# Windowed attention: outputs made feature by feature, probabilities normalised before their transposition

**Profiler page.** One profiled execution on the slowest core, in us unless ns is written; L12 is line 12 of the kernel. 1 busy time (PEld: TensorE's weight loads), 2 busy tenths in 40 slices (PEclk: granted clock), 3 DMA queues, 4 the chain that ended last, 5 costly groups with the idle time before them and its releaser, 6 DMA issues.

```text
span 3984.3 us, 166527 instructions
## 1 busy us (share of the span) xinstructions
PE 3702.1 (93%) x68864; PEld 2421.5 (61%) x68864; DVE 2896.7 (73%) x4240; ACT 2819.8 (71%) x4583; POOL 2597.3 (65%) x1946
## 2 busy tenths in 40 slices
PE   6998968999999999999999999999999999999997
PEld 2444425666666666666666666666666666666664
DVE  5666636777777777777778778777677777777875
ACT  3666646777777777777777777777677777777774
POOL 3212117777787777777777877777767777767672
PEclk7999978999999999999999999999999999999998
DMA  0000015555555555555555555555555555555553
GB/s 31 2 3 3 3 46 172 168 162 152 165 169 157 166 155 158 156 163 168 155 162 154 169 159 166 158 157 171 150 165 157 159 156 172 161 156 169 155 153 102
DMA packets 371436, 548.41 MB, mean 138 GB/s; under 512 B 57697, under 2 KB 268257, under 8 KB 370273
## 3 DMA queue, kind: packets, MB, share of 16 engines
q1 hardware_dynamic: 370272, 537.37, 47.1%
q10 hardware_dynamic: 384, 0.00, 0.0%
HBM read 21.50 MB, written 4.19 MB: 6 GB/s over the span
## 4 chain that ended last, share of the span: by engine, by line
PE 52%; DVE 10%; ACT 7%; issue 5%; DMA 5%; SPq 4%; POOL 2%; DVEq 0%; POOLq 0%; ACTq 0%
PE s_psum L1399 7%; PE ov_psum L1429 5%; PE ow_psum L1452 5%; PE ov_psum L1378 5%; PE t_psum L1440 4%; DVE qk_t L1594 3%; PE qk_psum L1491 3%; PE t_psum L1411 3%; SPq L998 3%; PE qk_psum L1502 3%; PE qk_psum L1343 2%; PE qk_psum L1345 2%; PE qk_psum L1344 2%; PE s_psum L1481 2%; DMA swapped<-xn 2%
## 5 line engine op out<-in xcount | busy, mean ns | idle before, releaser
L1117 POOL TENSOR_TENSOR swapped<-swapped,rope 128x512 f32<-128x512 f32 x768 | 1129.4, 1491 | 833.0 <-DMA swapped<-xn 822.7
L1594 DVE SCALAR_TENSOR_TENSOR qk_t<-norms,z 128x1024 f32<-128x1024 f32 x384 | 600.1, 1563 | 15.7 <-DMA norms<-rnx 10.9
L1213 ACT ACTIVATE v_in<-t_psum 128x512 f32<-128x512 f32 x384 | 229.0, 596 | 457.9 <-PE t_psum L1367 457.2
L1125 POOL TENSOR_TENSOR z<-z,swapped 128x512 f32<-128x512 f32 x384 | 547.3, 1425 | 0.0
L1123 POOL TENSOR_TENSOR z<-z,swapped 128x512 f32<-128x512 f32 x384 | 543.9, 1416 | 0.0
L1601 DVE TENSOR_REDUCE mx<-s_psum 128x8 f32<-128x512 f32 x384 | 265.7, 692 | 369.5 <-PE s_psum L1399 369.5
L1579 DVE TENSOR_TENSOR z<-qk_psum,rope 128x1024 f32<-128x1024 f32 x384 | 466.4, 1215 | 2.6 <-ACT xn L1178 2.3
L1429 PEld LDWEIGHTS ov_psum<-v_sh,pT 64*32 64x32 f32 x12288 | 323.8, 106 | 195.9 <-issue 195.7
L1178 ACT ACTIVATE xn<-qk_psum 128x1024 f32<-128x1024 f32 x384 | 392.0, 1021 | 67.3 <-PE qk_psum L1345 62.7
L1183 ACT ACTIVATE ln_std<-xn 128x1024 f32<-128x1024 f32 x384 | 407.3, 1061 | 12.2
L1429 PE MATMUL ov_psum<-v_sh,pT 64*32 64x65 f32 x12288 | 382.3, 220 | 35.1 <-DMA v_sh<-v_in 15.5
(11 more groups left out here) (158 smaller groups left out, 8158.6 us busy)
## 6 DMA issues: line engine op xcount, KB each, us to landing
swapped<-xn SPq DMA_DIRECT2D x768, 256.0 KB
norms<-rnx SPq DMA_DIRECT2D x1536, 128.0 KB
v_sh<-v_in SPq DMA_DIRECT2D x384, 195.0 KB, 3.0
v_sh<-v_in SPq DMA_DIRECT2D x288, 65.0 KB, 3.5
stage<-in_w_qkv SPq DMA_DIRECT2D x68, 128.0 KB
ln_x<-xres SPq DMA_DIRECT2D x48, 128.0 KB
ln_x<-xres SPq DMA_DIRECT2D x48, 127.8 KB
w_o<-in_w_o SPq DMA_DIRECT2D x12, 256.0 KB, 3.1
```

The costliest lines, as they stand in the source:

```text
L1117: pool.tensor_tensor(x, x, rope[:, q, 1, :], ALU.mult).then_inc(other_ready, 1)
L1125: pool.tensor_tensor(z[:, k, 1, :], z[:, k, 1, :], swapped[:, k, 1, :], ALU.add).then_inc(z_ready, 1)
L1594: dve.scalar_tensor_tensor(qk_t[:, k, :, WIN:WIN + S], rnb[:, k, :, :], RN_CLAMP, z[:, k, :, :], ALU.max, ALU.mult).then_inc(qk_ready, 1)
```

**Timings so far.**

| | before |
|---|---|
| median of 3 runs | 4001.16 us (3990.89 to 4007.61) |
| the profiled execution | 3986.07 us, its span 3984.3 us |
| mean granted TensorE clock | 0.971 |
| TensorE busy | 3702.1 us (93%) |
| VectorE busy | 2896.7 us (73%) |
| ScalarE busy | 2819.8 us (71%) |
| GpSimd busy | 2597.3 us (65%) |

**Reference program.**

```python
for i in range(6):
    x = attn_layer(shift_tokens(x), Wqkv[i], q_scale[i], k_scale[i], Wo[i]) + x
    x = ffn_layer(shift_tokens(x), ln_g[i], ln_b[i], W1[i], b1[i], W2[i], b2[i]) + x
...
# attn_layer: 16 heads of 64, windows of 32 rows
q, k, v = heads(x @ Wqkv)
q, k = l2norm(q) * qs, l2norm(k) * ks          # then rotated and scaled by position
sim = einsum('bhwie,bhwje->bhwij', q, look(k)) * 8.0   # own window and the one before: 32 x 64
sim = where(mask, -max, sim)
attn = softmax(sim, -1)
out = einsum('bhwij,bhwje->bhwie', attn, look(v))
return out @ Wo
...
# ffn_layer: layer norm, a * gelu(gate) with 341 features each, W2
```

**Modification.** The value products are turned round: the values are the weights (64 rows x 64 columns) and the transposed probabilities move (32 columns), so that the output comes with features on partitions, and only has to be copied to `oT`. The transposition `t_o`, `o_t` and the columns of ones go. Since the denominators no longer lie along partitions, VectorE now sums the probabilities, takes the reciprocal and multiplies the probabilities before `t_p` transposes them. In slots with up or down products (`late`), this normalisation stands behind `own_part` on VectorE, and `t_p` behind those products on TensorE; in the others both stand early. `copy_ot` moves ahead of the gates' copies on ScalarE. Waits are adapted. The rest of the diff removes the column of ones and one memset of it, and renames semaphores.

```diff
@@ -770,12 +770,12 @@
         pr = sb(part, "pr", [128, HALF, 2 * WIN])
         pe_ = sb(part, "pe_", [128, HALF, 2 * WIN])
         pT = sb(part, "pT", [128, 4, 128])
-        o_t = sb(part, "o_t", [128, 2, 4, WD])
         oT = sb(part, "oT", [128, 2, 4, 128])
-        v_in = sb(part, "v_in", [128, 2, T, HALF, WD + 1])
-        v_sh = sb(part, "v_sh", [128, 2, T, HALF, WD + 1])
+        v_in = sb(part, "v_in", [128, 2, T, HALF, WD])
+        v_sh = sb(part, "v_sh", [128, 2, T, HALF, WD])
         mx = sb(part, "mx", [128, HALF])
-        rden = sb(part, "rden", [128, 2, 4])
+        den = sb(part, "den", [128, HALF])
+        rden = sb(part, "rden", [128, HALF])
 
         kept = v_in[:, :, :, :, :].rearrange("p a j h d -> p (a j h d)")[:, 0:B * S].rearrange("p (b s) -> p b s", b=B)
         raw = xn[:, 0:4, :].rearrange("p (k q) t -> p k q t", k=2)
@@ -923,6 +923,9 @@
         def halves(ap):
             return ap.rearrange("p (h t) -> p h t", h=2)
 
+        def by_x(ap):
+            return ap.rearrange("p (x jj) t -> p x (jj t)", x=2)
+
         def layer_of(l, b):
 
             return l + b // B
@@ -1204,13 +1206,13 @@
                     act.activation(flat(pT[:, :, :]), t_psum[:, :], ACT.Copy).then_inc(pt_read, 1)
 
                 def copy_ot(l, n):
-                    act.wait_ge(ot_done, l * U + n + 1)
-                    act.activation(flat(oT[:, n % 2, :, :]), t_psum[:, :], ACT.Copy).then_inc(ot_read, 1)
+                    act.wait_ge(pv_done, l * U + n + 1)
+                    act.activation(by_x(oT[:, n % 2, :, :]), ov_psum[:, :, 0:256], ACT.Copy).then_inc(ot_read, 1)
 
                 def copy_values(l, g):
                     hf, j = g // 4 % 2, g % 4
                     act.wait_ge(v_done, l * U + g + 1)
-                    act.activation(v_in[:, hf, j, :, 0:WD], t_psum[:, :].rearrange("p (h d) -> p h d", d=WD), ACT.Copy).then_inc(v_read, 1)
+                    act.activation(v_in[:, hf, j, :, :], t_psum[:, :].rearrange("p (h d) -> p h d", d=WD), ACT.Copy).then_inc(v_read, 1)
 
                 def high_part(l, b):
                     k = b % 2
@@ -1272,11 +1274,14 @@
                         squares(l, s)
                         if s == 0 and span is HEAD:
                             copy_values(0, 0)
+                    if span.live(s - 4) and burst is None:
+                        copy_ot(l, s - 4)
                     for c in range(3):
                         b = span.batch(s, 5 + c)
                         if b is not None:
                             keep_gate(l, b, c)
-                    if span.live(s - 3) and burst is None:
+                    late = any(span.batch(s, k) is not None for k in (9, 10, 11))
+                    if span.live(s - 3) and burst is None and not late:
                         copy_pt(l, s - 3)
                     if burst is not None:
                         if span.live(s):
@@ -1288,10 +1293,10 @@
                     if span.live(s) and burst is None:
                         root_of(l, s, 0)
                         root_of(l, s, 1)
-                    if span.live(s - 4) and burst is None:
-                        copy_ot(l, s - 4)
                     if span.live(s) and burst is None:
                         root_of(l, s, 2)
+                    if span.live(s - 3) and late:
+                        copy_pt(l, s - 3)
                     if s % PAIRS == 1 and span.live(s) and span.live(s + 7):
                         high_part(l, s // PAIRS + 1)
                     b = span.batch(s, 1)
@@ -1350,10 +1355,8 @@
                     k, col = b % 2, V_AT + HALF * WD * hf
                     if g % PAIRS == 0:
                         pe.wait_ge(xs_parts_ready, (l * B + b) * 2 + 2)
-                    if span.live(g - 5):
-                        pe.wait_ge(ot_read, l * U + g - 4)
-                    elif g == 4:
-                        pe.wait_ge(pt_read, 1)
+                    if span.live(g - 4):
+                        pe.wait_ge(pt_read, l * U + g - 3)
                     elif g:
                         pe.wait_ge(v_read, g)
                     if g in (0, 4):
@@ -1369,7 +1372,7 @@
                 def sum_squares(l, n, span):
                     pe.wait_ge(sq_ready, l * U + n + 1)
                     if span.live(n - 4):
-                        pe.wait_ge(o_ready, l * U + n - 3)
+                        pe.wait_ge(ot_read, l * U + n - 3)
                     else:
                         since(pe, rnx_ready, n)
                     for bank in range(2):
@@ -1402,11 +1405,11 @@
                     ins.then_inc(s_done, 1)
 
                 def t_p(l, n, span):
-                    pe.wait_ge(exp_ready, l * U + n + 1)
+                    pe.wait_ge(even_ready, l * U + n + 1)
                     if span.live(n + 3):
                         pe.wait_ge(v_read, l * U + n + 4)
                     else:
-                        pe.wait_ge(ot_read, l * U + n - 1)
+                        pe.wait_ge(pt_read, l * U + n)
                     for i in range(4):
                         ins = nc.tensor.transpose(t_psum[:, 128 * i:128 * i + 128], flat(pe_[:, 2 * i:2 * i + 2, :]), ident[:, :])
                     ins.then_inc(pt_done, 1)
@@ -1415,30 +1418,22 @@
                     hp = n % PAIRS
                     hf = hp // 4
                     pe.wait_ge(pt_read, l * U + n + 1)
+                    since(pe, ot_read, l * U + n)
                     if span.live(n + 3):
                         pe.wait_ge(rnx_ready, l * U + n + 4)
                     if n % 4 == 0:
                         pe.wait_ge(vb_in[hf], (l * B + n // PAIRS + 1) * VB_IN)
                     alone(pe)
-                    for x in range(2):
-                        r = slice(64 * x, 64 * x + 64)
-                        for jj in range(2):
-                            for par in range(2):
-                                for c in range(4):
-                                    at, v_of = (WD + 1) * (2 * jj + par), (v_sh, v_in)[c % 2]
-                                    ins = nc.tensor.matmul(ov_psum[32 * c:32 * c + 32, x, at:at + WD + 1],
-                                                           pT[r, 2 * par + jj, 32 * c:32 * c + 32],
+                    for jj in range(2):
+                        for c in range(4):
+                            at, v_of = 128 * jj + 32 * c, (v_sh, v_in)[c % 2]
+                            for x in range(2):
+                                r = slice(64 * x, 64 * x + 64)
+                                for par in range(2):
+                                    ins = nc.tensor.matmul(ov_psum[64 * par:64 * par + 64, x, at:at + 32],
                                                            v_of[r, hf, 2 * jj + c // 2, 2 * (hp % 4) + par, :],
-                                                           start=True, stop=True)
+                                                           pT[r, 2 * par + jj, 32 * c:32 * c + 32], start=True, stop=True)
                     ins.then_inc(pv_done, 1)
-
-                def t_o(l, n, span):
-                    pe.wait_ge(o_ready, l * U + n + 1)
-                    pe.wait_ge(pt_read, span.count(l, n + 1))
-                    for i in range(4):
-                        x, jj = i // 2, i % 2
-                        ins = nc.tensor.transpose(t_psum[:, 128 * i:128 * i + 128], flat(o_t[:, x, 2 * jj:2 * jj + 2, :]), ident[:, :])
-                    ins.then_inc(ot_done, 1)
 
                 def out_proj(l, n):
                     b, hp = n // PAIRS, n % PAIRS
@@ -1517,22 +1512,20 @@
                         b = span.batch(s, 5 + c)
                         if b is not None:
                             gate_up(l, b, c, s, span)
-                    after_gelu = span.batch(s, 9) is not None
+                    gelu, after_gelu = (span.batch(s, k) is not None for k in (8, 9))
                     if after_gelu and span.live(s - 5):
                         out_proj(l, s - 5)
                     if span.live(s - 4):
                         values(l, s - 4, span)
-                    if span.live(s - 3):
-                        t_p(l, s - 3, span)
-                    gelu = span.batch(s, 8) is not None
+                    if not after_gelu and span.live(s - 5):
+                        out_proj(l, s - 5)
                     if gelu and span.live(s):
                         sum_squares(l, s, span)
-                    if not after_gelu and span.live(s - 5):
-                        out_proj(l, s - 5)
+                    late = any(span.batch(s, k) is not None for k in (9, 10, 11))
+                    if not late and span.live(s - 3):
+                        t_p(l, s - 3, span)
                     if not gelu and span.live(s):
                         sum_squares(l, s, span)
-                    if span.live(s - 4):
-                        t_o(l, s - 4, span)
                     b = span.batch(s, 9)
                     if b is not None:
```

(55 more changed lines are left out.)

**Outcome.** The edit cost 3.3% of the run time.

The changed kernel took 4139.09 us (median of 4 runs, 4118.1 to 4149.24), the kernel before 4004.39 us beside it: a ratio of 1.0334 with a 95% interval of 1.0285 to 1.0383. The profiled execution took 4118.1 us, its span 4116.3 us for 3984.3, at a mean granted clock of 0.962 for 0.971. The forecast was 3915 us, a gain.

What follows compares the result with a forecast made beforehand. TensorE's order was taken to bound the plain units. Per eight units 2.8 + 0.3 - 0.5 - 0.3 = 2.3 us, times 48 about 110 us, less some 25 for waits: 3915 us, range 3830 to 4030.

Steps and rivals of the forecast that it cites:

- VectorE's added work: On VectorE in every unit: row sum, reciprocal and SBUF multiplication replace reciprocal and PSUM multiplication, about 1.0 us more per unit.
- The four plain units: Units without large feed-forward steps, taken as TensorE-bound at perhaps 8.2 us each: fall to 7.5 us, 2.8 us per eight units.
- The removed transposition: Second transposition on TensorE: 0.58 us in the chain each unit removed, with the square sums' wait for VectorE's division.
- The turned value products: On TensorE, still 32 per unit, 64 weight columns and 32 moving: about 1.0 us again, 0.85 to 1.3.
- The GELU unit and the one behind it: Two units, 18.6 us together from maximum to second next maximum: gain 0.3 us.
- Two VectorE-heavy units: The unit with the root of the variance, becoming VectorE-bound, loses 0.5 us; another VectorE-heavy one loses 0.3.
- new waits at the v_sh transfers: Waits at the v_sh transfers: some 25 us taken off the gain of about 110 us.
- The way to slower: VectorE's added 1.0 us precedes q and k normalisation; value products at 1.3 us: about 4060 us; slower overall given 0.18.

**Why the prediction was wrong.**

A unit is a pair of heads of one batch, 384 in all. In every eight of them one has the feed-forward's GELU (the GELU unit), the three behind it have its large products, and four are plain: there the feed-forward has no more than gate products and small steps. A unit's time is the time from one maximum of scores on VectorE to the next.

The main cause of the loss is the division of the probabilities on VectorE: a sum of rows, a reciprocal and a multiplication in SBUF for each of 384 units. The changed kernel took 4139.09 us, 1.0334 of the kernel before; with those three operations left out it took 3981.75 us, 0.9974. The forecast was 3915 us, with 3830 to 4030 as the range.

**VectorE's added work was put at about 1.0 us a unit; it was 1.33 us.** This is the step that failed first. The three operations were sized well (677, 203 and 1030 ns, for the 203 and 691 ns that went). What was left out is what they do to the operation behind them: the normalisation of q and k, untouched by the diff, went from a mean of 1563 to 1927 ns, and in the plain units from 1.29 to 1.81 us to 2.23 to 2.28. Moved behind the sum of rows and the multiplication, it falls together with GpSimd's operations on SBUF: in the changed kernel it took at most 1.23 us in the 24 units in which GpSimd was busy for less than 0.2 us of it, and 2.08 us on average in the 227 in which GpSimd was busy for over 1.6 us of it. Where the division was put behind the normalisation of q and k in the four plain units of eight, with the same work, that took 1613 ns between 900 and 3900 us instead of 1917, and the time fell to 4089.54 us (ratio 1.0231 for 1.0334). So about 1.0 of the 3.6% hangs on the place of the division, and 2.6 are left in the better of the orders tried. The Trainium skill, SBUF — State Buffer, section "Who interferes with whom", says that a VectorE instruction with two SBUF inputs contends with a GpSimd instruction that reads SBUF. This case's trace agrees: 2.29 us beside GpSimd for an operation that takes 1.21 us at its shortest, with both of its inputs in SBUF, and 2.26 us for a GpSimd addition where the next one takes 1.28.

**The four plain units were to fall from 8.2 to 7.5 us each, bound by TensorE.** They rose, from 31.56 to 32.66 us together. The forecast took some 7 us for VectorE's work in them and so saw TensorE still as the bound. Before, a plain unit of 7.89 us held 5.76 us of VectorE's work and 2.13 us in which it was idle. The three operations, for the two that went, added 1.13 us, and the normalisation of q and k another 0.71 us: 7.60 us of work. VectorE's idle time fell to 0.56 us, which makes 8.16 us, and the scores waited 115.1 us in all for it. The start was also mis-sized: the forecast took these units as 8.2 us before, where they had 7.89. Without the division the same units took 30.67 us together. TensorE's idle time in the four of them was 0.7 us before, 2.7 us in the changed kernel and 0.9 us without the division. So TensorE was the bound before and VectorE is the bound after. With the division behind the normalisation of q and k these units took 7.90 us each, not 7.5, for a reason given at the end of this section.

**The removed transposition was taken as 0.58 us a unit off the path.** It was worth 1.1%: the kernel before with that transposition alone left out took 3954.52 us, ratio 0.989 (0.9854 to 0.9926). It was not worth its duration in the chain: TensorE's busy time fell by 0.39 us a unit, and three quarters of that came back as idle time. This alone would have made 3915 us unreachable even if VectorE's work had cost nothing.

**The turned value products were taken as 1.0 us again.** They took 1.14 us, with the wider weights loading in 135 ns for 106, and the output projection behind them 1.12 us for 1.02. That lay in the stated 0.85 to 1.3 us and cost nothing that shows in the plain units: the four have 30.67 us with them and no division, 30.64 with the old ones and no second transposition.

**The GELU unit and the one behind it were to gain 0.3 us.** They lost 1.49 us, nearly all in the one behind. Output features now go straight from PSUM to `oT` by ScalarE, which there comes late out of GELU and two table loads; the square sums write the same bank and by the kernel's semaphores wait until that copy has ended, 0.6 us after their own input. Of the 1.39 us lost behind GELU, 0.80 are there in the units at full clock (11.20 us for 10.40). The other 0.59 come from the clock. TensorE's gap before the square sums was 1.76 us on average, 0.53 before: in 19 of 42 such units the granted clock over the unit was about 0.86 (in the kernel before 1.00 in all 42), and four up products took up to 3.6 instead of 1.96 us, single ones 1223 instead of 592 ns, which is the lower level of 1.2 GHz for 2.4. With 14 products of no use put into the gap the clock was 1.00 in 39 of 42 units, none of the 42 had slow up products, and the unit fell from 11.79 to 11.27 us; with the copy given to VectorE it fell to 11.23. The Trainium skill, TensorE: Matmul & The Clock Gate, section "HAM oscillation — how this bites in real kernels", tells of gaps in the stream after which the clock is lowered and the products behind them are slow. The trace agrees: 1223 ns for 592 behind the gap. The Trainium skill, PSUM — Partial Sum Buffer, section "PSUM bank collisions raise a hardware error", has the accesses of two engines to the same bank and the same 32 partitions kept apart even where their columns differ. No run here tried the two together; here the outputs lie in columns 0 to 255 and the square sums in 384 to 511 of the same bank, and the wait for the copy is 0.6 us. This part is there with the division and without it (11.79 and 12.01 us).

**Two VectorE-heavy units were to lose 0.8 us together.** They lost 0.11. In their slots the division stands behind `own_part`, where VectorE used to wait for the feed-forward's products: 1.9 us of such waits in the two units before, 0.4 after. The multiplication took 0.70 and 0.80 us there and the normalisation of q and k was not longer than before.

**Some 25 us were taken off for new waits at the v_sh transfers.** TensorE's wait for them grew by 3.6 us, from 15.5 to 19.1. Its value products waited 40.2 us for VectorE's `rnx`, 6.0 before.

**The way to slower was seen and priced too low.** It named the work in front of the normalisation of q and k, with 4060 us. It had the scores wait behind VectorE's added work, and they did; it had value products of 1.3 us, which took 1.14, and the contention and the unit behind GELU were missing from it.

The account, in us per eight units of 69.56, times 48: the transposition gone, -0.84; value products turned, with the new order of TensorE's and ScalarE's instructions, the late copy and the clock of the unit behind GELU, +0.99, of which +1.21 in that unit; the division, +2.54, of which 0.70 by its place in the plain units. Together +2.69, 129 us. With the division behind the normalisation of q and k in the plain units VectorE has some 1.3 us idle in each again, and yet they stay 0.94 us, all four together, above the kernel without the division. TensorE's gaps account for most of that: 0.55 us before the square sums, which that order puts ahead of the transposition of the probabilities and which wait for ScalarE, and 0.29 us before that transposition; the kernel without the division has neither. So what is left of the loss is in part the new order's own, and no run separates it from VectorE's work. Why the clock falls in some of the units behind GELU and not in others stays open: the gaps before the square sums were 1.83 to 1.96 us in those with slow up products and 0.81 to 2.19 in the others.

**What to carry to other kernels.**

When work moves off a busy engine onto the next one, sum the other engine's instructions in series for each kind of stage, as closely as the saving is large: here 2.1 us of idle time, to be cut by 0.6, met 1.84 us of added work. Operations that read two SBUF tensors are priced by what GpSimd does at that moment, so an instruction put in front of them can lengthen them. And look at the kernel by kinds of stage before judging an order: moving the division everywhere changed the total by nothing that is clear of the noise, while it gained 1.17 us in the four plain units and 0.93 in the one behind GELU, and lost 2.19 in the GELU unit.

**What the runs showed that was not expected.**

- A gain of 0.58 us per unit in the chain, 384 times over (223 us), brought 41.5 us between the medians, 1.1%.
- Work without use on TensorE made a unit shorter: 14 products, 1.70 us, took 0.52 us off the mean of the 42 units behind GELU, by the clock.
- The normalisation of q and k, 128x1024 in float32, takes 1.21 to 2.32 us in one and the same kernel. It is short where GpSimd is idle and mostly long where GpSimd works beside it.
- A gap opened by VectorE's order lowered TensorE's clock as well: with the division behind the normalisation of q and k in all units, it fell within 36 of 41 GELU units, and the mean over the run was 0.949 for 0.962.
